# A row vector for all partitions: read 128 times from one address by ScalarE's queue, or laid out by the host and read plainly by SyncE's

## The chip, the cores and the metric

The kernel runs on the 8 cores of one Trainium2 chip, the same program on each with its own data; the cores exchange nothing. The metric is the device time of one execution in microseconds, which is that of the slowest core.

## The reference

One block of the "macaron" kind on x of 4 sequences of 1024 tokens, 256 wide, in float32: half a feed-forward network, attention, and half a feed-forward network again.

```python
x = x + 0.5 * ffn(layernorm(x))
x = x + attn(layernorm(x))
x = x + 0.5 * ffn(layernorm(x))

# ffn, 256 -> 704 -> 256
hdn = silu((xf @ gate_w.T) * gate_s) * ((xf @ up_w.T) * up_s)
out = (hdn @ down_w.T) * down_s

# attn, 16 heads, 128 + 64 (rope) wide, keys and values from a latent of 64
kv_ln = (kv_lat - mu) * rsqrt(var + 1e-5) * ln_g + ln_b
kv = kv_ln @ kv_up_w.T
```

Three row vectors matter here: `ln_g` (64), `ln_b` (64) and `down_s` (256). They lie along the free dimension of the tiles that they multiply, so each of the 128 partitions needs a copy of all 384 numbers.

## The kernel before, in words

Each core takes half a sequence as its own queries (512 tokens) and computes the keys of all 1024 tokens, so the first feed-forward network runs on all of them, in two chunks of 512. Matrix products are made in three terms of high and low parts (`products`, L556): ScalarE copies a tile to a rounded high part, VectorE or GpSimd subtracts it to get the low part.

Five programs, one per engine, are written out by hand and tied by semaphores. The order of each is fixed in the code:

- SyncE (L851 on) issues the loads: the first quarter of x, the gate and up weights gu in four pieces (L856; 256, 256, 512 and 384 KB), kvu (L857; 1024 KB), qn in two halves (L860), the second half of x (L861), dn (L862, L864), qp, kvd, the rope tables and ow.
- ScalarE (L978 on) issues the second quarter of x (L981), the scale columns (L982) and rows (L983), then waits for gu's first piece, makes the high parts of gu (L989), and after them the Silu of each of six tiles j (`ffn_gate`, L612) and the high parts of the hidden tiles.
- VectorE (L1160 on) makes norms 0 and 1, low parts of gu, and then `scale_keys` (L1182), which waits for kvu and for rows and multiplies the key half of kvu by `ln_g` (L1186) and copies a column (L1189). Only behind it comes the first hidden tile (`ffn_hidden`, L634). After the first hidden tile come `fold_keys` (L1194) and `sum_values` (L1199, L1202); after the second the statistics of norms 2 and 3, for which the second half of x is needed; after the third `scale_down` (L1223 to L1228), which needs dn, with the small multiply of the 64 last rows at L1228. wq_lo (L518) follows in four steps.
- TensorE runs `ffn_up` of chunk 0 (L579) with the products of kvu and qn beside it (`fold_query`, L485, and `fold_turn`, L502), then the transposes of norm 2 (L458), which wait for the third wq_lo, and `ffn_down` (L595).
- GpSimd makes low parts (L908, L640) and the roots of the norms.

rows is a tile of 128 partitions x 384 numbers (1.5 KB per partition, 192 KB). In DRAM it is one vector of 384 numbers; `partition_broadcast(P)` at L983 is a view of it with a step of 0 over the partitions. It is used at L1186, L1199, L1207 and L1223 to L1228. Later stages are 16 groups of attention (the first exponential, L1067, begins them) and the second feed-forward network.

Of the kernel before, what the change touches and what calls it, by code (L numbers as in the profile page):

```python
# [26 lines left out]
P = 128  # L27
# [45 lines left out]
def f32(ap):  # L73
    return ap.bitcast(F32)
# [203 lines left out]
def macaron(nc, x_in, gu_in, dn_in, scales_in, rows_in, kvd_in, qn_in, qp_in, kvu_in, ow_in, rope_in, qrope_in, out):  # L278
    x_dram = x_in.rearrange("(t p) d -> p t d", p=P)
    out_dram = out.rearrange("(t p) d -> p t d", p=P)  # L280
    with ExitStack() as top:
# [3 lines left out]
        def sbuf(ctx, name, shape, dt=F32):  # L285
            return ctx.enter_context(nc.sbuf_tensor(name, shape, dt))
# [78 lines left out]
        with ExitStack() as c:  # L365
            dn_raw = sbuf(c, "dn_raw", [P, MT, HID])
            kvd_raw = sbuf(c, "kvd_raw", [P, KH, P])
            rows = sbuf(c, "rows", [P, 2 * LAT + HID])
# [46 lines left out]
        ld, pr, ln = Loads(sem), Prepared(sem), NormSteps(sem)  # L415
# [301 lines left out]
        def store(eng, first, last_):  # L717

            eng.wait_ge(f2.xadd, last_ + 1)
            eng.dma_start(out_dram[:, first:last_ + 1, :], x[:, first:last_ + 1, :]).then_inc(stored, 16)  # L720
# [129 lines left out]
        with nc.Block() as block:  # L850
            @block.sync  # L851
            def _(sp):

                sp.dma_start(x[:, 0:HT, :], x_dram[:, 0:HT, :]).then_inc(ld.x[0], 16)
                for i, (c0, c1) in enumerate(GU_PIECES):
                    sp.dma_start(gu_raw[:, :, c0:c1], gu_in[:, :, c0:c1]).then_inc(ld.gu[i], 16)  # L856
                sp.dma_start(kvu[:, :, :, :], kvu_in).then_inc(ld.kvu, 16)  # L857
                for q in range(2):
                    heads = slice(q * NH // 2, (q + 1) * NH // 2)
                    sp.dma_start(qn_raw[:, heads, :], qn_in[:, heads, :]).then_inc(ld.qn[q], 16)  # L860
                sp.dma_start(x[:, CT:, :], x_dram[:, CT:, :]).then_inc(ld.x[2], 16)  # L861
                sp.dma_start(dn_raw[:, 0:FULL, :], dn_in[0:FULL * P, :].rearrange("(j p) o -> p j o", p=P)  # L862
                             ).then_inc(ld.dn, 16)
                sp.dma_start(dn_raw[0:TAIL, FULL, :], dn_in[FULL * P:INTER, :]).then_inc(ld.dn, 16)  # L864
                sp.dma_start(qp_raw[:, :, :, :], qp_in).then_inc(ld.qp, 16)
                sp.dma_start(kvd_raw[:, :, :], kvd_in).then_inc(ld.kvd, 16)
                sp.dma_start(cs[:, :, :, :], rope_in[:, 0:CT, :, :]).then_inc(ld.cs, 16)
                sp.dma_start(qcs[LAT:P, :, :], qrope_in[0]).then_inc(ld.qcs, 16)
                sp.dma_start(ow_raw[:, :, :], ow_in).then_inc(ld.ow, 16)
                sp.wait_ge(kv.rope, 2)  # L870
                sp.wait_ge(ld.cs, 16)
                sp.dma_start(cs[:, :, :, :], rope_in[:, CT:, :, :]).then_inc(ld.cs, 16)

                def maxima_rows(n):

                    sp.wait_ge(at.shhi, n + 1)
                    sp.dma_start(f32(q_hi[n % Q_BUFS][ONE:ONE + 1, :, :]), f32(sh_hi)).then_inc(at.shift, 16)
                    sp.wait_ge(at.shlo, n + 1)
                    sp.dma_start(f32(q_lo[n % Q_BUFS][ONE:ONE + 1, :, :]), f32(sh_lo)).then_inc(at.shift, 16)

                for n in range(NG):
                    sp.wait_ge(at.qlo, n + 1)
                    maxima_rows(n)
                    if n == PAIRS - LEAD_Q:
                        sp.wait_ge(at.rope, PAIRS)
                        sp.wait_ge(ld.qcs, 16)
                        sp.dma_start(qcs[LAT:P, :, :], qrope_in[1]).then_inc(ld.qcs, 16)
                store(sp, 0, 1)
                store(sp, 2, 2)
                sp.wait_ge(stored, 48)  # L890
# [88 lines left out]
            def _(act):  # L979

                act.dma_start(x[:, HT:CT, :], x_dram[:, HT:CT, :]).then_inc(ld.x[1], 16)  # L981
                act.dma_start(scales[:, :, :], scales_in).then_inc(ld.scale, 16)  # L982
                act.dma_start(rows[:, :], rows_in.partition_broadcast(P)).then_inc(ld.rows, 16)  # L983


                def gate_up_high(i):
# [843 lines left out]
```

## Time and profile before

| | us |
|---|---|
| three timed runs | 356.64, 359.05, 356.02; median 356.64 |
| the profiled execution | 356.61 |
| its span, slowest core (core 1) | 354.7 |
| its span, fastest core (core 3) | 348.8 |
| TensorE busy, core 1 | 326.9 (92%) |
| VectorE busy, core 1 | 269.4 (76%) |

The span runs from the first to the last instruction of a core. Times in a trace are us from the start of the core's span. Busy shares are averages over stages that have different limits. The clock column gives the TensorE clock granted, as a share of 2.4 GHz; at 0.50 it is 1.2 GHz.

### The profile page before, as it was taken

How to read it: one execution, taken by the hardware profiler on the slowest of the kernel's cores; microseconds unless marked ns; L12 is line 12 of the kernel's file. 1: busy time of each engine (PE TensorE's matmuls, PEld its weight loads, DVE VectorE, ACT ScalarE, POOL GpSimd, SP SyncE). 2: the span in 40 equal slices, each digit the busy share in tenths (PEclk: the TensorE clock that was granted, in tenths of full speed). 3: DMA queues.
4: the chain of work that ended last, by engine and by line, in shares of the span. 5: the costliest groups of instructions: out<-in, count | busy, mean ns of one | idle time of the engine just before them, and what ended most of it. 6: DMA issues, size and time to landing. Idle time of an engine off the chain costs nothing.

```text
span 354.7 us, 5649 instructions; the slowest of 8 cores (348.8 to 354.7 us)
## 1 busy us (share of the span) xinstructions
PE 326.9 (92%) x1860; PEld 260.4 (73%) x1860; DVE 269.4 (76%) x439; ACT 231.8 (65%) x423; POOL 212.3 (60%) x192
## 2 busy tenths in 40 slices
PE   5879796999879999999999999999999899999997
PEld 5857785888637676776776777867767577778986
DVE  3398779468896877978879779779788797885632
ACT  2636432252448988878879788788788688876432
POOL 3326416466637967858659668677596486543513
PEclk9699899899989999999999999999999999999999
DMA  6999100000000000000000000000000000000000
GB/s 111 310 316 339 66 2 0 12 5 1 3 0 2 0 0 3 0 0 2 15 2 2 0 2 1 1 2 0 0 2 2 2 0 0 2 1 2 0 31 31
DMA packets 5340, 11.30 MB, mean 32 GB/s; under 512 B 640, under 2 KB 4288, under 8 KB 4672
## 3 DMA queue, kind: packets, MB, share of 16 engines
q1 hardware_dynamic: 4608, 10.36, 9.1%
q10 hardware_dynamic: 704, 0.60, 1.2%
q8 instruction: 15, 0.25, 0.3%
q14 instruction: 13, 0.11, 0.1%
HBM read 10.36 MB, written 0.52 MB: 31 GB/s over the span
## 4 chain that ended last, share of the span: by engine, by line
PE 49%; DVE 30%; issue 6%; POOL 5%; ACT 4%; DMA 4%; SPq 1%; DVEq 0%; POOLq 0%; ACTq 0%
DVE mx L1313 9%; PE s_pair L1568 8%; PE pair L1495 6%; DVE rotated L1243 5%; PE pre_bank L1518 5%; PE pair L1597 4%; PE pair L1585 4%; DMA kvu<-in_kvu 4%; PE pair L579 3%; PE bank L595 3%; DVE q_sb L1243 3%; POOL odd_lows L833 2%; PE pre_bank L579 2%; PE pre_bank L668 2%; DVE xn L449 2%
## 5 line engine op out<-in xcount | busy, mean ns | idle before, releaser
L1067 ACT ACTIVATE prob<-s_pair,raise_p 128x512 f32<-128x512 f32 x128 | 88.0, 689 | 30.4 <-PE s_pair L1568 22.6
L1313 DVE TENSOR_REDUCE mx<-pre_bank 128x1 f32<-128x1024 f32 x58 | 70.6, 1217 | 6.7 <-PE pre_bank L1518 6.2
L1079 ACT ACTIVATE p_hi<-prob 128x512 fp32r<-128x512 f32 x120 | 75.5, 629 | 0.0
L833 POOL TENSOR_TENSOR odd_lows<-prob,p_hi 128x512 f16<-128x512 f32 x46 | 66.8, 1467 | 14.5 <-ACT p_hi L1079 13.5
L833 POOL TENSOR_TENSOR even_lows<-prob,p_hi 128x512 f16<-128x512 f32 x46 | 66.0, 1447 | 13.3 <-ACT p_hi L1079 11.4
L1568 PE MATMUL s_pair<-q_hi,kst_lo 128*128 128x512 f32 x128 | 51.9, 406 | 0.5 <-issue 0.3
L1568 PE MATMUL s_pair<-q_hi,kst_hi 128*128 128x512 f32 x128 | 50.1, 392 | 0.0
L1568 PE MATMUL s_pair<-q_lo,kst_hi 128*128 128x512 f32 x128 | 50.1, 392 | 0.0
L927 POOL TENSOR_TENSOR q_sb<-q_sb,rotated 64x512 f32<-64x512 f32 x16 | 20.6, 1287 | 42.6 <-DVE rotated L1243 42.5
L1518 PE MATMUL pre_bank<-kst_hi,q_hi 128*128 128x512 f32 x116 | 38.1, 410 | 7.9 <-DVE mx L1313 7.9
L1585 PE MATMUL pair<-p_hi,vst 128*128 128x512 f32 x128 | 39.8, 392 | 0.0
L1518 PEld LDWEIGHTS pre_bank<-kst_hi,q_hi 128*128 128x128 f32 x116 | 20.4, 189 | 19.0 <-issue 11.2
L640 POOL TENSOR_TENSOR h_lo<-hid,h_hi 128x512 fp32r<-128x512 f32 (+1 forms) x12 | 17.3, 1446 | 20.2 <-ACT h_hi L619 20.1
L1568 PEld LDWEIGHTS s_pair<-q_hi,kst_lo 128*128 128x128 f32 x128 | 24.1, 188 | 5.5 <-issue 1.1
L1568 PEld LDWEIGHTS s_pair<-q_hi,kst_hi 128*128 128x128 f32 x128 | 24.0, 188 | 5.4
L1585 PEld LDWEIGHTS pair<-p_hi,vst 128*128 128x128 f32 x128 | 23.9, 188 | 5.1
L1568 PEld LDWEIGHTS s_pair<-q_lo,kst_hi 128*128 128x128 f32 x128 | 24.1, 189 | 3.3
L1243 DVE TENSOR_TENSOR q_sb<-pair,qcs 64x512 f32<-64x512 f32 x14 | 9.7, 694 | 15.9 <-ACT q_sb L1024 15.2
L1243 DVE TENSOR_TENSOR rotated<-pair,qcs 32x512 f32<-32x512 f32 x28 | 19.4, 693 | 0.4
L833 DVE TENSOR_TENSOR even_lows<-prob,p_hi 128x512 f16<-128x512 f32 x18 | 18.7, 1040 | 0.4
L833 DVE TENSOR_TENSOR odd_lows<-prob,p_hi 128x512 f16<-128x512 f32 x18 | 17.5, 971 | 0.7 <-ACT p_hi L1079 0.4
L697 POOL TENSOR_TENSOR h_lo<-hid,h_hi 128x256 fp32r<-128x256 f32 (+1 forms) x12 | 8.8, 737 | 14.4 <-ACT h_hi L692 14.4
(243 smaller groups left out, 803.0 us busy)
## 6 DMA issues: line engine op xcount, KB each, us to landing
qn_raw<-in_qn SPq DMA_DIRECT2D x2, 1024.0 KB, 15.0
ow_raw<-in_ow SPq DMA_DIRECT2D x1, 2048.0 KB, 16.2
kvu<-in_kvu SPq DMA_DIRECT2D x1, 1024.0 KB, 13.6
qp_raw<-in_qp SPq DMA_DIRECT2D x1, 1024.0 KB, 13.4
dn_raw<-in_dn SPq DMA_DIRECT2D x1, 640.0 KB, 17.2
gu_raw<-in_gu SPq DMA_DIRECT2D x2, 256.0 KB, 7.8
gu_raw<-in_gu SPq DMA_DIRECT2D x1, 512.0 KB, 10.6
x<-in_x SPq DMA_DIRECT2D x1, 512.0 KB, 16.2
```

What stands on the lines that cost most here:

```text
L579: ins = pe.matmul(dst[:, tok], a[:, k, col:col + P], b[:, k, tok], start=(n == 0), stop=(n == len(terms) - 1))
L640: nc.gpsimd.tensor_tensor(h_lo[0:r, j, :], hid[0:r, j % 2, :], f32(h_hi[0:r, j, :]), ALU.subtract).then_inc(f.hlo, 1)
L833: vec.tensor_tensor(p_lo[n % 2][:, kt, :], prob[:, kt % PROB_BUFS, :], f32(p_hi[:, kt % SPLIT_BUFS, :]), ALU.subtract).then_inc(done, 1)
L927: nc.gpsimd.tensor_tensor(q_sb[LAT:P, :, :], q_sb[LAT:P, :, :], rotated[LAT:P, :, :], ALU.add).then_inc(at.qtok, 1)
L1067: nc.scalar.activation(prob[:, kt % PROB_BUFS, :], S_BANK[kt % 2], ACT.Exp, bias=raise_p[:, :], scale=SCALE).then_inc(at.e, 1)
L1079: nc.scalar.activation(p_hi[:, kt % SPLIT_BUFS, :], prob[:, kt % PROB_BUFS, :], ACT.Copy).then_inc(at.phi, 1)
L1243: ins = nc.vector.tensor_tensor(out[to, :, :], query_bank(n)[here, :].rearrange("p (h q) -> p h q", h=2), qcs[here, table, :].unsqueeze(1) ...
L1313: nc.vector.reduce_max(mx[n % 2][:, b:b + 1], maxima_bank(n, b), AX).then_inc(at.mx, 1)
L1495: ins = pe.matmul(query_bank(n)[:, h * HC:(h + 1) * HC], w[:, k, 2 * a + h, :], m[:, k, tok], start=(i == 0), stop=(i == len(terms) - 1))
L1518: ins = pe.matmul(maxima_bank(n, b)[:, e * 512:(e + 1) * 512], block_of(q_hi[n % Q_BUFS], b), kst_hi[:, e * 512:(e + 1) * 512], start=True ...
L1568: ins = pe.matmul(S_BANK[kt % 2], a[:, keys], b[:, :, :].rearrange("p h q -> p (h q)"), start=(t == 0), stop=(t == 2))
L1585: ins = pe.matmul(O_BANK, vst[:, kt, :], p_hi[:, kt % SPLIT_BUFS, :], start=(kt == 0), stop=False, skip_group_check=True)
```

## The change

The host repeats the vector of 384 numbers 128 times, so that the DRAM tensor has the tile's shape. The transfer is plain, and it is issued by SyncE behind the four gu pieces and ahead of kvu, no longer by ScalarE. The tile, its users and their waits stay as they are.

```diff
@@ SyncE
                 for i, (c0, c1) in enumerate(GU_PIECES):
                     sp.dma_start(gu_raw[:, :, c0:c1], gu_in[:, :, c0:c1]).then_inc(ld.gu[i], 16)
+                sp.dma_start(rows[:, :], rows_in).then_inc(ld.rows, 16)
                 sp.dma_start(kvu[:, :, :, :], kvu_in).then_inc(ld.kvu, 16)
@@ ScalarE
                 act.dma_start(x[:, HT:CT, :], x_dram[:, HT:CT, :]).then_inc(ld.x[1], 16)
                 act.dma_start(scales[:, :, :], scales_in).then_inc(ld.scale, 16)
-                act.dma_start(rows[:, :], rows_in.partition_broadcast(P)).then_inc(ld.rows, 16)
@@ host
-        "rows": np.concatenate([np.asarray(L0_attn_ln_g), np.asarray(L0_attn_ln_b), np.asarray(L0_ffn_down_s)]),
+        "rows": np.repeat(np.concatenate([np.asarray(L0_attn_ln_g), np.asarray(L0_attn_ln_b), np.asarray(L0_ffn_down_s)])[None], P, axis=0),
```

## Rows read from the trace of the kernel before

**Rows 1.** Spans and mean granted clock of cores 0, 1, 3, 6

```profile
core 0: 352.3 us, clock 0.974
core 1: 354.7 us, clock 0.976
...
core 3: 348.8 us, clock 0.980
...
core 6: 352.5 us, clock 0.985
```

**Rows 2.** Chain that ended last, core 1: start us, us, what

```profile
3.91 13.58 DMA kvu<-in_kvu
```

**Rows 3.** DMA issues, core 1: KB each, us to landing

```profile
x<-in_x ACTq DMA_DIRECT2D x1, 256.0 KB, 4.8
...
rows<-in_rows ACTq DMA_DIRECT2D x1, 192.0 KB, 8.5
```

**Rows 4.** Windows, cores 1 (three), 3, 0: from:to, busy by engine, clock, DMA share, GB/s

```profile
2.00:5.00 3.00, 3.00 (x17) 3.00 (x16) 0.00 (x0) 1.28 (x1) 0.00 (x0) 1.00 0.89 231
5.00:10.00 5.00, 2.41 (x13) 1.50 (x12) 4.09 (x16) 1.23 (x2) 1.82 (x4) 0.98 0.78 92
10.00:17.50 7.50, 6.94 (x31) 6.66 (x31) 1.84 (x3) 5.11 (x6) 3.12 (x2) 0.56 0.98 333
...
4.00:8.00 4.00, 2.48 (x14) 2.01 (x12) 3.25 (x14) 0.03 (x1) 1.82 (x4) 1.00 0.87 200
...
4.00:8.00 4.00, 2.49 (x14) 2.08 (x12) 2.83 (x13) 0.00 (x0) 1.82 (x4) 1.00 0.99 226
```

**Rows 5.** Timeline of SyncE's queue, core 1: start us, us, line, xcount

```profile
1.25 2.62 SPq L856 DMA_DIRECT2D gu_raw<-in_gu  x4
...
3.91 2.33 SPq L857 DMA_DIRECT2D kvu<-in_kvu  x1
```

**Rows 6.** Timeline of VectorE, core 1, in brackets the idle time before

```profile
17.58 2.08 DVE L1186 TENSOR_TENSOR kvu<-kvu,rows 128x1024 f32<-128x1024 f32 x1 [4.86 <-DMA kvu<-in_kvu]
...
19.78 0.74 DVE L634 SCALAR_TENSOR_TENSOR hid<-pre_bank,scales,sg 128x512 f32<-128x512 f32 x1
...
29.55 1.49 DVE L1226 TENSOR_TENSOR dn_raw<-dn_raw,rows 128x1280 f32<-128x1280 f32 x1 [1.04 <-DMA dn_raw<-in_dn]
30.95 1.52 DVE L1228 TENSOR_TENSOR dn_raw<-dn_raw,rows 64x256 f32<-64x256 f32 x1
```

**Rows 7.** Timeline of ScalarE, the first Silu, cores 1 and 3

```profile
16.64 0.69 ACT L612 ACTIVATE sg<-pair,scales 128x512 f32<-128x512 f32 x1
...
15.65 0.69 ACT L612 ACTIVATE sg<-pair,scales 128x512 f32<-128x512 f32 x1
```

**Rows 8.** Timeline of TensorE, transposes of norm 2, cores 1 and 3

```profile
39.12 0.66 PE L458 MATMUL s_pair<-ident,xn 128*128 128x128 f32 x4 [2.04 <-DVE wq_lo L518]
...
35.34 0.66 PE L458 MATMUL s_pair<-ident,xn 128*128 128x128 f32 x4 [0.83 <-DVE wq_lo L518]
```

**Rows 9.** Timeline of VectorE, core 3

```profile
15.60 1.49 DVE L1186 TENSOR_TENSOR kvu<-kvu,rows 128x1024 f32<-128x1024 f32 x1 [4.46 <-issue]
...
17.21 0.74 DVE L634 SCALAR_TENSOR_TENSOR hid<-pre_bank,scales,sg 128x512 f32<-128x512 f32 x1
...
27.73 0.41 DVE L1228 TENSOR_TENSOR dn_raw<-dn_raw,rows 64x256 f32<-64x256 f32 x1
```

**Rows 10.** DMA share of core 1 in 40 slices of 8.9 us, in tenths

```profile
DMA  6999100000000000000000000000000000000000
```

**Rows 11.** The exponentials, cores 1 and 3: ns min/median/max, first to last start us

```profile
L1067 ACT ACTIVATE prob<-s_pair,raise_p x128: 672/690/729, 106.9 to 323.1; 128x512 f32<-128x512 f32 x128
...
L1067 ACT ACTIVATE prob<-s_pair,raise_p x128: 677/690/733, 100.8 to 317.3; 128x512 f32<-128x512 f32 x128
```

**Rows 12.** Windows, cores 1 and 3, columns as in rows 4

```profile
60.00:65.00 5.00, 5.00 (x19) 3.90 (x18) 2.06 (x4) 2.37 (x4) 0.53 (x1) 0.66 0.00 0
...
60.00:65.00 5.00, 5.00 (x35) 4.57 (x34) 3.40 (x17) 1.43 (x3) 2.35 (x6) 1.00 0.13 31
```

## The prediction

> **What bounds the kernel now.** I read the spans of the cores first [rows 1]. The profiled execution took 356.61 us, its slowest core (core 1) spans 354.7 us, so 1.9 us lie around the span; the three timed runs have a median of 356.64, the same. The slowest core sets the time, so what the change is worth is asked of each core and then the largest is taken.
>
> Second, the chain that ended last on core 1 [rows 2]. One piece stands out at the start: the transfer of kvu, issued at 3.91 us, is on the chain for 13.58 us, until 17.49. Everything VectorE does next hangs on it, since `scale_keys` waits for kvu and rows together.
>
> Third, the DMA issues by size and time to landing [rows 3]. On ScalarE's queue the 256 KB of x land in 4.8 us, and the 192 KB of rows, issued 1 us later, in 8.5 us, from 1.8 to about 10.3. Three quarters of the bytes take nearly twice as long. What is different about them is that all 128 partitions read the same 1.5 KB.
>
> Fourth, what the DMA engines moved in stretches [rows 4]. Core 1 moves 333 GB/s from 10 to 17.5 us, but 92 GB/s from 5 to 10, with the engines still 78% busy. They are occupied and bring little, and the dip opens after x and closes when rows has landed. Cores 3 and 0 show a milder dip, 200 and 226 GB/s from 4 to 8 us. I take the rows transfer as the cause: its reads of one address are served slowly and occupy all 16 engines, and the gate and up weights and kvu, on the other queue, stand behind them. SyncE had them ready: its four gu issues take 2.62 us together, and the issue of kvu then lasts 2.33 us, which looks like a queue that is full [rows 5].
>
> **The change, part by part.**
>
> *Source.* The bytes moved into SBUF stay 192 KB [rows 3]. At 333 GB/s that is 0.59 us of the stream; this is the price I take, since the gu pieces and kvu, with a row per partition of their own, run at that rate. The other bound is the old cost, 8.5 us to landing. The dip on core 1 is (333 - 92) x 5 us = 1.2 MB not moved, 3.6 us at 333 GB/s. On core 3 it is (333 - 200) x 4 = 0.53 MB or 1.6 us, on core 0 (333 - 226) x 4 = 0.43 MB or 1.3 us. As rows' own bytes are in the moved ones on both sides, these are what the stream gains. Bounds: nothing if the dip has another cause, 3.6 us if all goes.
>
> *Kvu's new landing.* Ahead of kvu and with it are 256 + 256 (x), 6 (scales), 1408 (gu), 192 (rows) and 1024 KB (kvu), by the shapes, 3142 KB of 1024 bytes or 3.22 MB. By 5 us 3 x 0.231 = 0.69 MB are moved; the remaining 2.52 MB at 333 GB/s take 7.6 us, to 12.6. In the trace 0.69 + 0.46 + 2.50 = 3.65 MB were moved by kvu's landing at 17.5, 0.43 MB or 1.3 us more than needed, so I add 1.4 us and put its landing at 14.0. That is 3.5 before 17.5, which agrees with the dip.
>
> *Queue.* SyncE issues one DMA more ahead of kvu, 0.6 us like a gu piece [rows 5]. It delays the issue of kvu, qn, x, dn, qp, kvd, the rope tables and ow by 0.6 us, but their data is wanted only when the stream comes to it: kvu would be issued at 4.5 and its bytes are due near 10. If that cover were gone, 0.6 us would be lost. ScalarE is rid of one issue; it waits for gu's first piece afterwards anyway, so nothing. No semaphore wait is added; only `scale_keys` and what follows it use rows, and rows stands ahead of kvu in one queue, so kvu remains the later of the two. The host's copying is outside the time.
>
> The engines are shared in any case: the Trainium skill, "DMA: Bandwidth & Descriptors", section "Issuing engines are not separate DMA queues", says that DMAs of SyncE and ScalarE run on the same 16 engines and interleave. By that rule the move alone gives no bandwidth and would leave the sum at 356.6 or 0.6 above; rows 4, where SyncE's transfers are starved by one of ScalarE's, agree with the sharing.
>
> *What VectorE gains on core 1.* Today it multiplies kvu at 17.58, after 4.86 us of waiting, and does the first hid at 19.78 [rows 6]. With kvu at 14.0 the multiply ends by 16.1 (it took 2.08), and hid waits for the gate instead: the Silu ran from 16.64 to 17.33, behind a table load that came directly after the last gu piece; on core 3, whose gu pieces landed earlier, it ended at 16.34 [rows 7]. On core 1 the first product is set by x and not by gu, so I take hid there between the two ends, at 16.95, 2.8 us earlier. The next wait is 1.04 us for dn at 29.55 [rows 6]; the stream gains 3.6 and VectorE 2.8, so 0.8 of this wait goes too. Sum 3.6 us by the transposes of norm 2, which now start at 39.12 after 2.04 us of idle TensorE, waiting for wq_lo [rows 8]. TensorE itself would allow more: on core 3 the same transposes come at 35.34, with 0.83 us of idle time.
>
> *What is late next, and the other cores.* Core 3 has its kvu multiply at 15.60 and hid at 17.21 [rows 9]; hid can come at 16.4 (Silu), 0.8 earlier, plus some tenths as the first gu piece lands earlier. From 40 us on the stream has ended [rows 10], so a gain is carried on whole if the clock allows: from the first exponential to the end it is 247.8 us on core 1 (106.9 to 354.7) and 248.0 on core 3 (100.8 to 348.8) [rows 1, 11]. Core 1 ends at 354.7 - 3.6 = 351.1. Core 0 is taken to gain 1.0, between core 3's 0.8 at hid and its own dip of 1.3: 352.3 - 1.0 = 351.3. Core 6 (352.5) is put at 1.3: 351.2. The slowest core is then 351.3, and with 1.9 around it 353.2 us: 3.4 less than 356.61, or 1.0%. The change helps the worst cores by 3.6 and the kernel by 3.4, since the others stand right behind.
>
> **The rivals.**
>
> *More goes than the stall.* Between the transposes [rows 8] and the first exponential [rows 11] core 1 needs 67.8 us and core 3 65.5. From 60 to 65 us core 1's clock was granted at 0.66, a stretch of 1.2 GHz after TensorE's idle time, and core 3's at 1.00 [rows 12]. Also the small multiply of dn_raw takes 1.52 us on core 1 and 0.41 on core 3 [rows 6, 9], by whether GpSimd works beside it. If the earlier transfers put every core on core 3's pattern, 2.3 + 1.1 us go as well: 353.2 - 3.4 = 349.8. For it: core 3 is the kernel as it runs when it waits little. Against it: all eight cores must run so, and core 0, with the mildest dip, still spans 352.3 us [rows 1].
>
> *The dip isn't the broadcast's.* All cores begin to load at once; if it is this that starves the engines, or if rows' time is only a symptom, the stream stays as it is: 356.6, up to 357.2 with SyncE's extra issue. For it: the dip's depth differs between cores though all issue the same, and core 3 dips already at 4 us. Against it: x, moved in the same crowd, took 4.8 us for more bytes.
>
> *Slower: rows stays slow and now stands in line.* If what is slow is writing rows' 1.5 KB packets and not reading one address, then in the new place nothing can pass them: gu lands early, but kvu comes behind a stall of the same 3.6 us and an issue of 0.6, so at 18.1 on every core, core 3's kind included. That gives 357.2. With the 1.1 us at dn_raw and another 2.3 us of low clock on the slowest core it would be 360.6. It decides from the point where rows needs more than 4 us of the stream. Against it: gu pieces with packets of 1 to 2 KB keep 333 GB/s in rows 4.
>
> **How the numbers follow.** The forecast, 353.2, has 0.60; its own range is 352.2 to 354.4, from the clock's and the wait's play of about 1 us. The more-goes case has 0.18 (349.8), the other cause, whole or in part, 0.14 (354.9 to 357.2), the line 0.08 (357.2 to 360.6). A measurement of this kernel can tell about 1%, 3.6 us, from no change: faster by over 1% means below 353.1. Half of the forecast, 0.30, and the 0.18 are below: 0.48. The other half, the 0.14 and half of the line are within: 0.48. Slower 0.04. The range of 350.6 to 357.0 leaves out the deeper part of the more-goes case and most of the line.
>
> **What would show it.** Right: rows lands in 2 to 5 us of its first packet's turn and before kvu; core 1 moves over 280 GB/s from 5 to 10 us; kvu's multiply starts near 14 on all cores, not at 15.6 to 17.6; the first hid near 17 on all; the first exponential of the slowest core at 103.4, not 106.9; 248 us from there as before. Wrong: a dip of the same depth with rows behind gu (another cause), a dip moved to 9 to 13 us (the line), or kvu early and the first exponential not earlier, which would mean that the clock took it back.

## The result and the profile after

The changed kernel takes 354.88 us, the median of 16 runs (353.71 to 364.64), against 356.47 (355.14 to 359.05, 16 runs) for the kernel before beside it. The ratio is 0.9966, with a 95% interval of 0.9952 to 0.9981: faster by 0.34%, some 1.2 us (the two medians lie 1.6 apart), where 3.4 us were forecast. That lies in the stated range of 350.6 to 357.0 us, at about a third of the gain. One of the 16 executions (364.64 us) ran in a slower state that shows in some executions; the ratios, intervals and means below leave such executions out, the medians do not.

The profiled execution took 356.41 us, 1.5 above its own median, so its slowest cores show the trouble somewhat larger than usual. The spans come first, as before [rows 1].

```profile
core 1: 350.6 us, clock 0.979
core 2: 349.1 us, clock 0.984
core 3: 353.0 us, clock 0.985
core 4: 354.5 us, clock 0.971
```

Core 1, the slowest before, has lost 4.1 us. The slowest is now core 4, which stood at 351.1 before, and core 3 has gone from 348.8 to 353.0. The gain on the bad core is there, and it doesn't reach the kernel. Which core is the slowest is no property of the core: in the 15 executions that count, each of the cores 0 to 6 is it at least once.

The DMA issue of rows on core 4, the slowest, answers to [rows 3]:

```profile
rows<-in_rows SPq DMA_DIRECT2D x1, 192.0 KB, 8.4
```

8.4 us from issue to landing looks unchanged, but it now stands behind 1.4 MB of gate and up weights, so this number says nothing about rows alone. The windows do. Columns as in [rows 4]; the first two lines are core 1, then core 3, then core 0.

```profile
5.00:10.00 5.00, 2.61 (x14) 1.76 (x13) 3.81 (x15) 1.81 (x4) 1.82 (x4) 0.80 0.87 247
10.00:17.50 7.50, 7.50 (x36) 6.88 (x35) 2.70 (x5) 4.88 (x7) 4.17 (x2) 0.68 1.00 327
...
4.00:8.00 4.00, 3.07 (x15) 2.39 (x13) 3.33 (x14) 0.00 (x0) 1.82 (x4) 1.00 0.80 186
...
4.00:8.00 4.00, 2.51 (x12) 2.11 (x11) 2.85 (x13) 0.63 (x1) 1.82 (x4) 1.00 0.90 223
```

Core 1's stream went from 92 to 247 GB/s between 5 and 10 us. Cores 3 and 0 still move 186 and 223 from 4 to 8 us, as they did before with 200 and 226: their mild dip was not removed.

In the timelines of VectorE, core 1, then 3, then 4, the reader is to see kvu's multiply, the first hid, and the statistics of norm 2 with their wait for x (as [rows 6, 9]).

```profile
16.06 1.22 DVE L1186 TENSOR_TENSOR kvu<-kvu,rows 128x1024 f32<-128x1024 f32 x1 [4.72 <-DMA kvu<-in_kvu]
17.41 0.75 DVE L634 SCALAR_TENSOR_TENSOR hid<-pre_bank,scales,sg 128x512 f32<-128x512 f32 x1
24.20 0.75 DVE L429 BATCH_NORM_STATS2 bn<-x 128x6 f32<-128x256 f32 x2 [0.78 <-DMA x<-in_x]
...
15.98 1.22 DVE L1186 TENSOR_TENSOR kvu<-kvu,rows 128x1024 f32<-128x1024 f32 x1 [4.74 <-DMA kvu<-in_kvu]
17.33 0.74 DVE L634 SCALAR_TENSOR_TENSOR hid<-pre_bank,scales,sg 128x512 f32<-128x512 f32 x1
25.09 0.75 DVE L429 BATCH_NORM_STATS2 bn<-x 128x6 f32<-128x256 f32 x2 [1.74 <-DMA x<-in_x]
29.33 1.52 DVE L1228 TENSOR_TENSOR dn_raw<-dn_raw,rows 64x256 f32<-64x256 f32 x1
...
15.53 1.73 DVE L1186 TENSOR_TENSOR kvu<-kvu,rows 128x1024 f32<-128x1024 f32 x1 [3.73 <-DMA kvu<-in_kvu]
17.38 0.75 DVE L634 SCALAR_TENSOR_TENSOR hid<-pre_bank,scales,sg 128x512 f32<-128x512 f32 x1
25.22 0.75 DVE L429 BATCH_NORM_STATS2 bn<-x 128x6 f32<-128x256 f32 x2 [1.81 <-DMA x<-in_x]
```

The first hid comes at 17.4 on all three. On core 1 that is 2.4 us earlier, on core 3 0.1 later. On cores 3 and 4 VectorE then waits 1.8 us for x.

TensorE's transposes of norm 2, cores 1, 4 and 5, then those of norm 4 on core 4, show what that wait turns into (as [rows 8]). Behind them stand, in a fence of their own, those of norm 2 before, cores 4 and 5:

```profile
36.63 0.66 PE L458 MATMUL s_pair<-ident,xn 128*128 128x128 f32 x4 [1.94 <-DVE wq_lo L518]
...
37.60 1.12 PE L458 MATMUL s_pair<-ident,xn 128*128 128x128 f32 x4 [2.73 <-DVE wq_lo L518]
...
37.34 0.66 PE L458 MATMUL s_pair<-ident,xn 128*128 128x128 f32 x4 [2.73 <-DVE wq_lo L518]
...
59.20 1.30 PE L458 MATMUL s_pair<-ident,xn 128*128 128x128 f32 x8 [2.96 <-DVE xn L449]
```

```profile
37.16 0.65 PE L458 MATMUL s_pair<-ident,xn 128*128 128x128 f32 x4 [2.73 <-DVE wq_lo L518]
...
38.07 0.66 PE L458 MATMUL s_pair<-ident,xn 128*128 128x128 f32 x4 [0.82 <-DVE wq_lo L518]
```

And the windows of 38 to 66 us, which hold both places, cores 1, 3, 4 and 5 after, and then in a fence of their own cores 3, 4 and 5 before:

```profile
38.00:66.00 28.00, 25.04 (x155) 22.02 (x155) 19.74 (x46) 8.72 (x13) 11.52 (x15) 0.94 0.00 1
...
38.00:66.00 28.00, 25.04 (x147) 22.05 (x145) 19.32 (x40) 8.12 (x12) 10.06 (x11) 0.88 0.00 1
...
38.00:66.00 28.00, 25.04 (x137) 22.00 (x135) 18.43 (x33) 8.09 (x12) 10.00 (x10) 0.84 0.00 1
...
38.00:66.00 28.00, 25.04 (x146) 22.11 (x146) 19.19 (x40) 8.12 (x12) 10.00 (x12) 0.88 0.00 1
```

```profile
38.00:66.00 28.00, 24.87 (x154) 21.55 (x154) 21.03 (x48) 9.56 (x15) 12.33 (x16) 1.00 0.03 6
...
38.00:66.00 28.00, 25.04 (x158) 22.10 (x157) 19.99 (x47) 8.48 (x13) 11.16 (x13) 0.94 0.00 1
...
38.00:66.00 28.00, 24.82 (x164) 21.88 (x165) 21.28 (x48) 9.42 (x15) 12.49 (x15) 1.00 0.00 1
```

Core 4 idles 2.73 and 2.96 us, and the clock of the stretch behind is 0.84, where it was 0.94 before after the same two pauses. Core 3, which paused 0.83 us ahead of norm 2 before [rows 8] and pauses 2.73 now, had 1.00 and has 0.88. Core 5, which the broadcast had stalled, does the same: its first hid comes 2.9 us earlier (17.04, 19.96 before), but its wait for x went from 0.18 to 1.90 us, the pause from 0.82 to 2.73 and the clock from 1.00 to 0.88. From 38 to 42 us after the change the five cores whose pause was 2.17 us or longer (0, 3, 4, 5 and 7) were granted 0.50 to 0.57, the three with 0.82 to 1.94 us (1, 2 and 6) 1.00. The pause of 2.96 us ahead of norm 4 stands on all eight cores, before and after. The DMA share, the last number but one, is close to 0: the stream is over there. The exponentials, cores 1, 3 and 4, answer to [rows 11]:

```profile
L1067 ACT ACTIVATE prob<-s_pair,raise_p x128: 672/688/725, 102.5 to 319.0; 128x512 f32<-128x512 f32 x128
...
L1067 ACT ACTIVATE prob<-s_pair,raise_p x128: 673/688/725, 105.3 to 321.5; 128x512 f32<-128x512 f32 x128
...
L1067 ACT ACTIVATE prob<-s_pair,raise_p x128: 672/689/725, 106.5 to 322.9; 128x512 f32<-128x512 f32 x128
```

From the first exponential to the end it is 248.1, 247.7 and 248.0 us, as it was. All of the difference arises ahead of it.

### The profile page after: what moved, and what is told of

It reads as the page before. It is cut to its first block, busy times and chain, and to the rows that moved or that the text cites. A ratio compares the mean times of both kernels' runs of the same rounds, so it can differ in the third digit from the quotient of the medians.

```text
span 354.5 us, 5649 instructions; the slowest of 8 cores (349.1 to 354.5 us)
## 1 busy us (share of the span) xinstructions
PE 327.9 (93%) x1860; PEld 261.6 (74%) x1860; DVE 269.1 (76%) x439; ACT 231.0 (65%) x423; POOL 212.0 (60%) x192
## 4 chain that ended last, share of the span: by engine, by line
PE 46%; DVE 29%; issue 7%; POOL 5%; DMA 5%; ACT 4%; SPq 2%; DVEq 0%; POOLq 0%; ACTq 0%
DVE mx L1313 9%; PE s_pair L1568 8%; PE pair L1495 6%; DMA x<-in_x 5%; DVE rotated L1243 5%; PE pre_bank L1518 5%; PE pair L1597 4%; PE pair L1585 4%; PE bank L595 3%; DVE q_sb L1243 3%; POOL odd_lows L833 2%; PE pre_bank L668 2%; PE pair L579 2%; DVE xn L449 2%; DVE ctx_tok L1356 2%
## 5 line engine op out<-in xcount | busy, mean ns | idle before, releaser
L833 DVE TENSOR_TENSOR odd_lows<-prob,p_hi 128x512 f16<-128x512 f32 x18 | 17.4, 969 | 0.7 <-ACT p_hi L1079 0.4
```

The source lines that it names most:

```text
L833: vec.tensor_tensor(p_lo[n % 2][:, kt, :], prob[:, kt % PROB_BUFS, :], f32(p_hi[:, kt % SPLIT_BUFS, :]), ALU.subtract).then_inc(done, 1)
```

## The experiments

Ratios are to the kernel before, run beside it on the same chip. The first four shared a chip (before 355.61 us), 5 to 8 one (357.15), 9 and 10 one (356.21), 11 and 12 one (356.43). The change alone was run beside none of them, so comparisons with it go by the ratios. The letters that the expectations use stand for theories that they spell out.

**1. The host's layout alone**, still on ScalarE's queue.

```diff
-                act.dma_start(rows[:, :], rows_in.partition_broadcast(P)).then_inc(ld.rows, 16)
+                act.dma_start(rows[:, :], rows_in).then_inc(ld.rows, 16)
```

> The host's layout alone: the plain rows stay on ScalarE's queue, where the broadcast stood. Theory A (reading one address is the slow thing): no core moves under 200 GB/s from 5 to 10 us, rows lands within 5.5 us of its issue instead of 8.5, kvu's multiply starts at 15.2 to 16.1 on all cores, and the time is that of the whole change, 354.9 us (ratio to before 0.996). Rival B (the move to SyncE's queue is what helped, because rows no longer gets turns between the gu pieces): the dip of 92 GB/s and kvu's multiply at 17.3 to 17.6 on some cores remain, and the time is 356.5 (ratio 1.000).

Measured: 354.87 us, ratio 0.9971 (0.9956 to 0.9986), the same as the whole change. From the old place rows lands in 5.9 to 6.9 us on the eight cores (a little over the 5.5 expected). With the broadcast it took 8.0 to 8.5 on cores 1, 2, 5 and 7 and 5.7 to 6.6 on the other four, so the 8.5 of [rows 3] speaks for the stalled cores alone. Core 7, which had 8.2:

```profile
rows<-in_rows ACTq DMA_DIRECT2D x1, 192.0 KB, 5.9
```

No core moves less than 246 GB/s from 5 to 10 us, and kvu's multiply starts at 15.4 to 15.8 on all of them; the windows of cores 1 and 2:

```profile
5.00:10.00 5.00, 2.05 (x12) 1.53 (x11) 3.91 (x15) 0.99 (x2) 1.83 (x4) 0.83 0.93 260
...
5.00:10.00 5.00, 3.17 (x13) 2.08 (x12) 3.42 (x14) 1.47 (x3) 1.82 (x4) 1.00 0.97 265
```

**2. The move alone**, the broadcast kept.

```diff
+                sp.dma_start(rows[:, :], rows_in.partition_broadcast(P)).then_inc(ld.rows, 16)
                 sp.dma_start(kvu[:, :, :, :], kvu_in).then_inc(ld.kvu, 16)
...
-                act.dma_start(rows[:, :], rows_in.partition_broadcast(P)).then_inc(ld.rows, 16)
```

> The move alone: the broadcast read is issued by SyncE between gu and kvu. Theory A: the slow reads now stand in one line ahead of kvu, nothing passes them, and the dip of 2 to 4 us comes after gu, at 9 to 13 us; kvu's multiply starts at 17.5 to 19 on every core, x for norm 2 lands 1 to 3 us later than with the change, and the time is 357 to 359 us (ratio 1.002 to 1.007). Rival B: no such dip, kvu's multiply at 16, ratio 0.996 as with the whole change.

Measured: 356.09 us, ratio 1.001 (0.9995 to 1.0025). The dip moved, as the rival of the line had it, but only on cores 0, 3, 4 and 6 (163, 142, 156 and 147 GB/s from 9 to 13 us); cores 1, 2, 5 and 7 kept 328 to 353. That missed the expectation, which had it on every core and a longer time. The windows of cores 2 and 3, and the multiplies that follow from them:

```profile
9.00:13.00 4.00, 3.37 (x17) 3.16 (x18) 2.35 (x4) 3.12 (x5) 1.25 (x1) 0.62 1.03 349
...
9.00:13.00 4.00, 3.82 (x18) 3.56 (x17) 1.61 (x3) 2.91 (x4) 1.53 (x1) 0.50 1.04 142
```

```profile
14.89 2.12 DVE L1186 TENSOR_TENSOR kvu<-kvu,rows 128x1024 f32<-128x1024 f32 x1 [3.36 <-DMA kvu<-in_kvu]
...
17.90 1.23 DVE L1186 TENSOR_TENSOR kvu<-kvu,rows 128x1024 f32<-128x1024 f32 x1 [6.66 <-DMA kvu<-in_kvu]
```

So the source is what counts, and its place decides only where the stall falls. The Trainium skill, "DMA: Bandwidth & Descriptors", section "Issuing engines are not separate DMA queues", says that a second issuing engine saves only the time of the issue itself; both runs agree with it (0.9971 with the broadcast gone and no move, 1.001 with the move alone).

**3. No rows at all.** A memset of ones by GpSimd stands in for the transfer, which leaves out the norm's weights and biases and the down projection's scales; everything else is done.

```diff
-                sp.dma_start(rows[:, :], rows_in).then_inc(ld.rows, 16)
...
+                nc.gpsimd.memset(rows[:, :], 1.0).then_inc(ld.rows, 16)
```

> The changed kernel without the transfer of rows: GpSimd fills the tile with ones early (the norm weights, biases and down scales are left out of the computation). It prices what rows still costs. Theory A with the bytes at full rate: kvu's multiply starts 0.6 us earlier than with the change, near 15.1 to 15.5, the first hid near 16.7, but x for norm 2 then bounds VectorE, landing 0.6 earlier, and the time is 354.3 (ratio to before 0.994). Rival C (rows is the remaining cause of the 223 GB/s from 4 to 8 us): these stretches rise to 300 GB/s or more and kvu's multiply starts at 14.0, time 353.2 or less.

Measured: 354.22 us, ratio 0.9959 (0.9943 to 0.9975). Sending rows plainly costs less than the intervals can separate (0.65 us between the medians of runs 1 and 3). From 4 to 8 us the cores still move 194 to 252 GB/s; core 3's window:

```profile
4.00:8.00 4.00, 2.71 (x14) 2.08 (x12) 3.26 (x14) 0.66 (x2) 1.82 (x4) 1.00 0.82 194
```

This is the run against the prediction's pricing: with no rows on the chip the mild dip is as deep as before, and kvu's multiply starts at 14.88 to 15.90, not at 14.0. The first hid comes at 16.8 to 17.8 all the same, since the multiply now runs beside GpSimd and takes up to 2.59 us (see the last section).

**4. x ahead of the second half of qn**, to take away the wait of cores 3 and 4.

```diff
-                sp.dma_start(x[:, CT:, :], x_dram[:, CT:, :]).then_inc(ld.x[2], 16)
...
+                    if q == 0:
+                        sp.dma_start(x[:, CT:, :], x_dram[:, CT:, :]).then_inc(ld.x[2], 16)
```

> The changed kernel with one exchange in SyncE's order: the second half of x goes ahead of the second half of qn. Theory D (what hides the gain is VectorE's wait for x at norm 2, 0.4 to 1.9 us on six cores after the change, and what follows it): x lands 3 us earlier, this wait is 0 on all cores, the third hid comes at 25.4 instead of 26.8, VectorE may wait for dn instead, by up to 1 us, TensorE's idle time ahead of the transposes of norm 2 falls from 2.7 towards 0.8 us and the time is 352.5 to 353.7 us (ratio to before 0.989 to 0.992). Rival E (dn or TensorE's clock takes it back): the transposes of norm 2 stay at 37.3 or the first exponential at 105 to 106, ratio 0.996.

Measured: 354.42 us, ratio 0.9963 (0.9948 to 0.9977), no different from the change. The wait for x is gone on all cores and one for dn, 0.2 to 2.0 us, has come for it; core 5 on VectorE:

```profile
23.25 0.74 DVE L429 BATCH_NORM_STATS2 bn<-x 128x6 f32<-128x256 f32 x2
...
28.08 1.73 DVE L1227 TENSOR_TENSOR dn_raw<-dn_raw,rows 128x1280 f32<-128x1280 f32 x1 [2.04 <-DMA dn_raw<-in_dn]
```

The stream as a whole is late by that much, and which transfer is waited for is a matter of order. TensorE still idles 1.4 to 2.2 us ahead of norm 2 on seven cores. That the wait for x by itself took the gain back is thereby refuted.

**5, 6, 7. TensorE kept busy** in the two idle stretches, by transposes of the identity into a free bank: 12 ahead of norm 2 (run 5), 20 ahead of norm 4 (run 6), both (run 7).

```diff
+                for _ in range(12):
+                    pe.transpose(bank[7][:, 0:P], ident[:, :], ident[:, :])
                 pe.wait_ge(pr.wq_lo, N_FOLD - 1)
...
+                        for _ in range(20):
+                            pe.transpose(bank[0][:, 0:P], ident[:, :], ident[:, :])
```

> The changed kernel with 12 transposes of the identity into a free bank ahead of TensorE's wait for wq_lo (some 1.3 to 1.6 us of work for a gap of 0.8 to 2.7 us). Theory F (TensorE's idle time here, 1.4 to 2.7 us on seven cores after the change, is followed by a stretch at 1.2 GHz in ffn_down, which gives the gain back): no core has a clock under 0.9 from 38 to 46 us, hid 5 to the first exponential takes 65 us or less on all cores but one or two (up to 67.8 before), and the time is 353.5 us (ratio to before 0.993). Rival G (the clock's drops are at the second gap, before norm 4's transposes, or later): ratio 0.996 to 0.998, the late cores still take 66 to 67 us.

> The changed kernel with 20 transposes of the identity ahead of the transposes of norm 4, where TensorE idles about 3 us near 55 to 59 us. Theory F: the stretch at 1.2 GHz that follows on most cores (clock 0.57 in a window of 4 us on cores 0 and 6) is gone, 1 to 1.7 us per core, and the time is 353.5 us (ratio 0.993) since the slowest cores have one stretch at either gap. Rival G': a later gap pays instead (near 96 us) and the ratio stays at 0.996.

> Both fillings in the changed kernel. Theory F: no core shows a clock under 0.9 from 38 to 66 us, hid 5 to the first exponential takes 62.5 to 64.5 us on all cores, the spread of the spans falls from 5 us to 3, and the time is 351.5 to 353 us (ratio 0.986 to 0.990). Rival: ratio over 0.993.

Measured: 354.5 us, ratio 0.993 (0.991 to 0.9949); 354.94, 0.9942 (0.9924 to 0.9959); and 353.14, 0.9896 (0.9876 to 0.9915). Runs 5 and 7 have the ratio expected. Run 6 lies between its two theories, and its interval meets that of the change alone (0.9952 to 0.9981), so what the second filling is worth by itself isn't shown. Core 4's windows in run 5 and in run 6: where the transposes stand the clock is 1.00, and in the other place it falls.

```profile
38.00:42.00 4.00, 4.00 (x35) 3.86 (x34) 3.23 (x6) 2.72 (x5) 1.92 (x2) 1.00 0.00 0
58.00:62.00 4.00, 4.00 (x19) 3.34 (x17) 1.17 (x3) 1.53 (x3) 0.54 (x1) 0.76 0.00 0
```

```profile
38.00:42.00 4.00, 4.00 (x25) 4.00 (x23) 2.60 (x5) 1.11 (x2) 1.45 (x2) 0.57 0.00 0
58.00:62.00 4.00, 4.00 (x23) 3.29 (x23) 2.46 (x6) 2.37 (x4) 0.14 (x1) 1.00 0.00 0
```

With both (run 7) the same core 4 has 1.00 throughout, and its first exponential starts at 102.4, not at 106.5:

```profile
38.00:66.00 28.00, 27.21 (x185) 24.38 (x185) 21.04 (x49) 8.80 (x14) 12.22 (x16) 1.00 0.01 3
```

All eight cores are at 1.00 there, and their spans lie within 349.2 to 351.2 us.

**8. The same filling on the kernel before** tells whether the change gains because of it, or only beside it.

> Both fillings in the kernel before, without the change. Theory F: with the clock held, the change's gain of 1.5 to 2 us at the first hid of the slow cores reaches the end whole, so this kernel is 2 us slower than e7_busy_both: 353.5 to 355 us (ratio to before 0.992 to 0.996). Rival H (the waits for x and dn take the gain back by themselves, whatever the clock does): it is within 0.7 us of e7_busy_both.

Measured: 355.98 us, ratio 0.9963 (0.9948 to 0.9977), just above the range expected. The ratios of runs 7 and 8, same chip, lie 0.0067 apart: with the clock held, the change is worth about 2.4 us. The filling by itself brings the kernel before 0.37%. The broadcast stalled cores 0, 3, 4 and 6 in this execution (91, 74, 106, 99 GB/s from 5 to 10 us); their spans are 351.5 to 354.2, those of the others 349.3 to 350.7.

**9. The scales behind rows on SyncE**, to see whether that small transfer makes the mild dip.

```diff
+                sp.dma_start(scales[:, :, :], scales_in).then_inc(ld.scale, 16)
...
-                act.dma_start(scales[:, :, :], scales_in).then_inc(ld.scale, 16)
```

> The changed kernel with the scale columns (6 KB in rows of 48 bytes) moved from ScalarE's queue, where they run at 3.7 to 4.7 us, to SyncE's, behind rows and ahead of kvu. It asks what the dip that is left from 4 to 8 us (186 to 256 GB/s on the cores of the changed kernel) comes from. Theory I (the tiny rows of scales hold the engines): 4 to 8 us rises to 290 GB/s or more on all cores, kvu's multiply starts at 14.8 to 15.3, and the time gains up to 0.7 us at most, since the wait for x or dn and the clock follow (ratio to before 0.995). Theory J (it is the start of all loads at once, or the landing of x): the dip stays at 186 to 256 GB/s and the ratio at 0.996 to 0.997.

Measured: 355.65 us, ratio 0.9985 (0.9971 to 1.0), no gain. The dip from 4 to 8 us stays (195 to 259 GB/s), as theory J had it, though the ratio is above that of either theory; core 7:

```profile
4.00:8.00 4.00, 3.08 (x15) 2.40 (x13) 3.40 (x15) 0.63 (x1) 1.82 (x4) 1.00 0.86 195
```

**10. Run 7 with x ahead of qn's second half** (runs 7 and 4 together).

> e7_busy_both (TensorE kept busy at both gaps) with the second half of x ahead of the second half of qn. Theory K (with the clock held, VectorE's wait for x of 0.6 to 1.2 us on five cores is what is left of the loads): that wait goes, dn is waited for instead, up to 1.5 us as in e4_x_ahead_of_qn1, and the time is within 0.6 us of e7_busy_both (353.1), ratio to before 0.988 to 0.991. If dn did not matter it would be 352.2 (ratio 0.986).

Measured: 353.0 us, ratio 0.9919 (0.9897 to 0.9942), a little above the ratio expected, and nothing beyond run 7. The wait for x is 0 on all cores, and on core 3 dn is waited for by 2.10 us.

**11 and 12. Runs 7 and 8 again**, on another chip, side by side.

> e7_busy_both once more, beside its twin without the change on the same chip. If the change is worth more when the clock is held (2.4 us, as e7 against e8 gave, and not the 1.2 to 1.6 us that it brings alone), this kernel's ratio to before is 0.988 to 0.992 and lies 0.005 to 0.008 below the twin's. If e7 against e8 was chance, the two lie 0.002 to 0.004 apart.

> The twin: e8_busy_both_on_before once more. Ratio to before 0.995 to 0.998 if the change is worth 2.4 us with the clock held; some cores show kvu's multiply at 17.6 us or later and the dip of about 100 to 150 GB/s from 5 to 10 us, one core of each neighbouring pair (0 and 1, 2 and 3, 4 and 5, 6 and 7).

Measured: 353.03 us, 0.99 (0.9873 to 0.9927), and 355.74 us, 0.9975 (0.9956 to 0.9995). The intervals don't meet: the change is worth 2.7 us, 0.76%, with the clock held. In run 12 the stalled cores are 1, 3, 5 and 6. Windows of cores 4 and 5, then the spans of the four cores 3 to 6:

```profile
5.00:10.00 5.00, 3.17 (x13) 2.09 (x12) 2.45 (x11) 0.72 (x2) 1.82 (x4) 1.00 0.95 259
...
5.00:10.00 5.00, 2.49 (x13) 1.55 (x10) 4.24 (x16) 1.23 (x2) 1.83 (x4) 0.81 0.95 119
```

```profile
core 3: 353.8 us, clock 0.975
core 4: 349.3 us, clock 0.994
core 5: 353.6 us, clock 0.975
core 6: 351.7 us, clock 0.990
```

Core 5, stalled, spans 4.3 us more than core 4 beside it, which is not. In run 11 every core multiplies kvu at 15.7 to 16.2 and spans 349.6 to 350.9. The slowest core spans 351.3 us in the mean over the executions of run 7 and of run 11, against 353.7 in run 8 and 353.9 in run 12, while the mean over all cores falls by 1.0 only: the change takes more from the slowest core than from the mean one.

## Why the prediction was wrong in size

*The source starves the stream: right.* Core 1 went from 92 to 247 GB/s, run 1 gives the whole effect without the move, and run 2 moves the stall with the broadcast.

*The move costs and gives nothing: right within the intervals.* SyncE's issue takes 0.6 us. Run 1 and the whole change differ by 0.05% in ratio, with intervals 0.3% wide; kvu's multiply starts at 15.4 to 15.8 us in run 1 and at 15.5 to 16.1 with the move, so a cost of some 0.2 us there is not excluded.

*The step "the dip on core 1 is 3.6 us, kvu lands at 14.0": too large.* It took 333 GB/s as what the stream would do from 5 us on. Without the broadcast core 1 moves 247 there, so by the same sum it gains (247 - 92) x 5 / 333 = 2.3 us. Kvu's multiply starts at 16.06, only 1.5 us earlier, and not at 14.0. The rest is in the term of 1.4 us for bytes that are moved before kvu has landed and aren't needed for it: core 1 had moved 3.65 MB by then before, and 3.9 MB after (242 GB/s from 2 to 5 us, 247 to 10, 327 behind), where the sum needs 3.22. Run 3, without any rows, has the same 4 to 8 us as before, so 333 was never on offer that early. All loads start together; what holds the stream at 190 to 260 GB/s then is not rows (run 3) nor the scales (run 9), and stays open.

*The first hid on core 1: 2.4 us earlier, 2.8 were forecast, and part of that is luck.* 1.5 us are kvu's. The other 0.9 is the multiply's own time, 1.22 us in place of 2.08, which the prediction had left at 2.08. It was so long before because GpSimd's low parts of gu ran until 18.58 us, beside it; after, they end at 15.73. On core 7, also stalled before, GpSimd works until 17.41, and the multiply, which starts 1.8 us earlier, takes 2.72 us in place of 1.77, so that the first hid gains only 0.9:

```profile
13.21 4.20 POOL L909 TENSOR_TENSOR gu_lo<-gu_raw,gu_hi 128x1024 fp32r<-128x1024 f32 x2 [4.11 <-ACT gu_hi L989]
...
15.77 2.72 DVE L1186 TENSOR_TENSOR kvu<-kvu,rows 128x1024 f32<-128x1024 f32 x1 [2.77 <-DMA kvu<-in_kvu]
```

*The step "core 3's dip is 1.6 us, core 0's 1.3; core 0 gains 1.0, core 6 1.3": failed.* These dips belong to that early phase. In the profile of before the broadcast stalled cores 1, 2, 5 and 7, whose kvu multiplies started at 17.3 to 17.6; the others were at 15.6 to 16.3 and had little to gain. After, core 3's is at 15.98 (15.60 before) and core 0 spans 352.9 us (352.3 before). The prediction put a number on the unstalled cores from a rate and didn't ask whether their first hid, already at 17.2, could come earlier at all: it is at 17.3 to 17.4 after.

*The step "a gain is carried on whole if the clock allows": failed.* On core 1, with which it reckoned, the transposes of norm 2 start 2.5 us earlier (3.6 forecast), and the first exponential 4.4: from the one to the other it takes 65.9 us in place of 67.8, with the clock at 0.94 from 38 to 66 us in place of 0.88. That the core ends at 350.6, where 351.1 was forecast, is luck: a stream that gained less and a clock that gave more. On cores 3 and 5 it went the other way. On core 3 the wait for x at norm 2 grew from 0.26 to 1.74 us, TensorE's pause ahead of the transposes from 0.83 to 2.73, and a stretch at 1.2 GHz followed: the transposes start 2.1 us later than before (37.47 against 35.34 [rows 8]), and from there to the first exponential it takes 67.8 us in place of 65.5. On core 5, of the 2.9 us gained at the first hid 0.7 are left at the transposes, and it then needs 67.8 us in place of 65.4: its first exponential comes at 105.1, before at 103.5. So a stalled core too can lose its whole gain. Core 4 had the wait (1.74, now 1.81) and the pause (2.73) before as well. It starts the transposes at 37.60, before at 37.16, but then needs 68.9 us in place of 65.9: the same pause, followed by more time at 1.2 GHz than in the profile before. The prediction had no such core in its sum, though one stood in the trace: core 4, unstalled, at 351.1 us with a clock of 0.94.

Runs 5 to 8, 11 and 12 test that: with TensorE held busy in both places (7, 8, 11 and 12) the clock is 1.00 on every core from 38 to 66 us, and the same change is worth 2.4 to 2.7 us instead of 1.2. So of the 3.4 us forecast some 0.7 to 1.0 are what the stream and the first hid gave less, and some 1.2 to 1.5 went to the clock, as differences of ratios that were not taken side by side. Why the clock stays low longer after one pause of 2.73 us than after another was not settled. Nor is it shown why the wait for x grew on core 3. That the formerly stalled cores now take their share of the memory would be one reason: core 3 moved 302 GB/s from 20 to 24 us before and 256 after, but the mean of the eight cores is 285 before and 283 after, core 4 went from 247 to 268, and no run settles it.

One thing the prediction couldn't have from a single trace: which core is stalled, and which is the slowest, changes between executions (last section). A sum by core numbers from one execution prices that execution. What counts for the kernel is the slowest of eight cores, and in each of the four profiles with the broadcast four of them are stalled.

The rival "More goes than the stall" named the clock as the thing that decides, with the wrong sign: it had all cores follow core 3's clean path, and in the profile after core 3 left it. Run 7 puts all eight on such a path (64.6 to 65.1 us from the transposes of norm 2 to the first exponential) and takes 353.1 us, not the 349.8 of the rival. "The dip isn't the broadcast's" (354.9 to 357.2) lies nearest to the time measured. It was true for part of the dip, the mild one on every core, and false for the deep one.

## What to carry to other kernels

Price a stall that some cores have and others don't from the cores that lack it: they show the rate and the time that will be reached, and they give the new slowest core. Before a gain on one core is written down for the kernel, ask of every other core what it waits for next. Look at the clock behind each pause of TensorE before a gain is added up: here pauses of 2.73 and 2.96 us stood ahead of dense stretches, and a few idle transposes in them brought 0.25 to 0.37% by themselves, the change 0.34%, and the two together 1.0% (353.0 to 353.1 us, the fastest version here). And when a transfer is to land earlier, ask what the work behind it will then run beside.

## What the runs showed of the hardware

One row of 1.5 KB read by 128 partitions made a deep stall on exactly one core of each of the pairs 0 and 1, 2 and 3, 4 and 5, 6 and 7, in each of the four profiled executions that had it: cores 1, 2, 5, 7 before, 0, 3, 4, 6 in runs 2 and 8, and 1, 3, 5, 6 in run 12. The other of the pair kept 235 to 287 GB/s in that stretch (328 to 353 in run 2, where it lies later). Which one it is changes: runs 8 and 12 are the same kernel on two chips, and on the chip of run 12 it was cores 1, 3, 5 and 6 in the profiled execution, while by the spans another execution has cores 1, 2, 4 and 7 as the late ones (352.5 to 354.1 us, the others 348.1 to 350.6). That is a pattern of four profiles; its cause wasn't tried.

The multiply of 128 x 1024 by rows took between 1.22 and 2.72 us in the profile after, in the same program on different cores. How long depends on GpSimd: where its subtraction gu_lo was done by the start or at most 0.16 us behind it, the multiply took 1.22 to 1.24 us; where it ran on longer, the multiply ended 1.07 to 1.09 us after it (0.66 us beside each other and 1.73 us on core 4, 0.82 and 1.89 on core 2, 1.64 and 2.72 on core 7). That holds for all 80 of these multiplies in the profiles of before, after and runs 1 to 4, 7, 8, 11 and 12: the multiply behaves as if it stood still while GpSimd's subtraction ran. The small one of 64 x 256 took 1.51 to 1.53 us in the same profiles where GpSimd's subtraction h_lo ran beside it and 0.41 us where it didn't. On core 3 it went from 0.41 to 1.52 in the profile after, with no line of the change on it: h_lo runs from 28.43 to 30.57 us there, and the multiply starts at 29.33.
